# Order of TensorE's work in a tile: the upward expert product before the last group of edge products

## The edit

In each tile of the `tiles` loop, TensorE issues the upward product of the next tile ahead of the third group of edge products of the tile's last batch, instead of behind it.

```diff
                             turn_h(k, j)
                             if n == 2:
                                 graph.multiply(pe, batch + 1, 1, 1 - p)
+                            up(k, j + 1, e_up)
+                            if n == 2:
                                 graph.multiply(pe, batch + 1, 2, 1 - p)
                             else:
                                 graph.multiply(pe, batch, 2, p)
-                            up(k, j + 1, e_up)
                         expert_tiles(pe, k.b, tile)
```

## The program it belongs to

```python
def _bank_residual(x2, Wr, br, W1, b1, W2, b2):
    # ... softmax routing gives expert, gate, keep and slot of each row
    buf = jnp.zeros((e * CAP, d), x2.dtype).at[slot].add(xd)
    buf = buf.reshape(e, CAP, d)
    h = jax.nn.gelu(jnp.einsum('ecd,edf->ecf', buf, W1) + b1[:, None, :], approximate=False)
    out = jnp.einsum('ecf,efd->ecd', h, W2) + b2[:, None, :]
    y = out.reshape(e * CAP, d)[slot]
    return y * (gate * keep.astype(x2.dtype))[:, None]

# later graph layer (the matrix A of the kernel holds its edge weights)
exp_e = jnp.exp(weighting_gate - m)
row_sum = jax.ops.segment_sum(exp_e, src, num_segments=n_nodes)
atten_e = exp_e / (row_sum[src] + 1e-06)
out0 = jax.ops.segment_sum(atten_e[:, None] * Mfeat[dst], src, num_segments=n_nodes)
out1 = jax.ops.segment_sum(atten_e[:, None] * Mfeat[src], dst, num_segments=n_nodes)
```

## Baseline

| | before |
|---|---|
| time, median of 3 runs | 792.24 us (790.42 to 793.28) |
| the profiled execution's own time | 790.7 us |
| its span | 788.8 us |
| TensorE busy | 725.0 us (92%) |
| VectorE busy | 510.3 us (65%) |
| ScalarE busy | 233.6 us (30%) |
| upward products (L1991) | 396.3 to 601.3 us of the span |

### One profiled run, no edit

How to read it: one execution, slowest core, us unless ns; L and a number is a source line. 1 busy time by engine, 2 the same in 40 slices (tenths; PEclk the granted TensorE clock), 3 DMA queues, 4 the chain that set the end, 5 groups by cost and what they waited for, 6 DMA issues and landing times.

```text
span 788.8 us, 13108 instructions
## 1 busy us (share of the span) xinstructions
PE 725.0 (92%) x4069; PEld 528.6 (67%) x4070; DVE 510.3 (65%) x1220; ACT 233.6 (30%) x469; POOL 82.6 (10%) x103
## 2 busy tenths in 40 slices
PE   3989998899999999698899999999999899999698
PEld 2545555685867888455577777677776578877565
DVE  5678887858030846568667787487784666277543
ACT  4511112611313311430022223322325566111440
POOL 8000000000000000617201000130001211000000
PEclk9999999999999999799999999999999899999999
DMA  9920000000030000654547634462223413000002
GB/s 308 405 110 1 1 1 2 1 0 1 1 130 1 1 0 1 208 210 187 208 154 254 207 107 145 124 208 83 80 85 98 147 38 107 1 0 0 27 27 78
DMA packets 39965, 73.82 MB, mean 94 GB/s; under 512 B 3600, under 2 KB 13652, under 8 KB 39659
## 3 DMA queue, kind: packets, MB, share of 16 engines
q1 hardware_dynamic: 35010, 57.18, 21.3%
q0 software_dynamic: 4496, 15.49, 5.8%
q10 hardware_dynamic: 408, 0.50, 0.2%
HBM read 47.65 MB, written 25.51 MB: 93 GB/s over the span
## 4 chain that ended last, share of the span: by engine, by line
PE 36%; DVE 5%; ACT 3%; issue 3%; DMA 2%; DVEq 1%; ACTq 0%
PE PS L1991 7%; PE PS L316 7%; PE PS L2006 6%; PE PS L1676 2%; PE PS L1685 2%; PE PS L2096 2%; PE PS L1980 2%; PE PS L1659 1%; PE PS L2104 1%; PE PS L1637 1%; PE PS L1628 1%; DMA back<-expert_out,slot 1%; PE PS L1999 1%; DMA xg<-routed 1%; PE PS L2109 1%
## 5 line engine op out<-in xcount | busy, mean ns | idle before, releaser
L316 PEld LDWEIGHTS PS<-hot_key_a,hot_w_a 128*128 128x128 bf16 x972 | 72.7, 98 | 29.8 <-issue 20.8
L316 PE MATMUL PS<-hot_key_a,hot_w_a 128*128 128x160 bf16 x972 | 87.6, 233 | 4.9 <-DVE A L273 2.1
L203 DVE TENSOR_TENSOR hot_w_a<-hot_src_a,part 128x768 bf16<-128x768 bf16 x162 | 85.6, 553 | 8.1 <-DVE hot_key_a L196 5.7
L417 PE MATMUL PS<-XT,w_gate 128*128 128x256 f32 x320 | 86.3, 393 | 0.0
L435 PE MATMUL PS<-w_gnn,XT 128*128 128x512 f32 x160 | 78.3, 615 | 2.1 <-DMA w_gnn<-in_gnn_w 2.1
L1991 PE MATMUL PS<-W,xgT 128*128 x272 | 67.4, 392 | 2.0 <-ACT xgT L2253 2.0
L2006 PE MATMUL PS<-W,hT 128*128 x136 | 65.3, 602 | 0.1
L417 PEld LDWEIGHTS PS<-XT,w_gate 128*128 128x128 f32 x320 | 55.6, 193 | 5.6 <-issue 1.4
L316 PEld LDWEIGHTS PS<-hot_key_c,hot_src_c 128*128 128x128 bf16 x324 | 26.1, 99 | 46.1 <-issue 20.7
L1991 PEld LDWEIGHTS PS<-W,xgT 128*128 128x128 f32 x272 | 49.9, 193 | 8.3 <-issue 2.7
L316 PE MATMUL PS<-hot_key_c,hot_src_c 128*128 128x160 bf16 x324 | 41.1, 236 | 8.5 <-DVE hot_key_c L196 7.6
(11 more groups left out here) (284 smaller groups left out, 1267.0 us busy)
## 6 DMA issues: line engine op xcount, KB each, us to landing
routed<-zeros SPq DMA_DIRECT2D x2, 4352.0 KB, 26.5
xg<-routed SPq DMA_DIRECT2D x34, 256.0 KB, 2.8
expert_out<-yo SPq DMA_DIRECT2D x34, 256.0 KB, 2.1
W<-in_W_sp SPq DMA_DIRECT2D x16, 512.0 KB, 8.5
X<-in_x SPq DMA_DIRECT2D x8, 512.0 KB, 6.3
W<-in_W_fq POOLq DMA_DIRECT2D x8, 512.0 KB, 5.1
W<-in_W_fq SPq DMA_DIRECT2D x8, 512.0 KB, 4.5
w_gnn<-in_gnn_w SPq DMA_DIRECT2D x2, 1024.0 KB, 14.7
```

Of the source, the lines that this page charges most:

```text
L203: return dve.tensor_tensor(to.rearrange("p r (m t) -> p r m t", t=2), hot.rearrange("p r (m t) -> p r m t", t=2), pairs(part[:, m, :, :, : ...
L316: mm = pe.matmul(self.bank(i, p)[:, 0:KW], rows[:, r, :], self.hot_key[:, p, r, :], start=(j == 0 and (s == 0 or not self.weighted)), stop ...
L417: m = pe.matmul(PS[4 + g % 2][:, 0:CH], w_gate[l][:, k, g * P:(g + 1) * P], XT[:, k, ds(c * CH, CH)], start=(k == 0), stop=(k == KD - 1))
```

## Measured

New time over old: 1.0055, so slower.

The changed kernel takes 797.74 us (median of 20 runs, 792.21 to 800.63) against 792.37 us for the kernel before, timed in the same way. The ratio is 1.0055, with a 95% interval from 1.0039 to 1.0072: it is slower, by about 3 to 6 us.

A forecast was written before the change was run, and what follows sets the result against it. TensorE and VectorE were taken to run almost in step, TensorE with almost no idle time. To 792 us the prediction added 13 for one-batch tiles (12 to 15) and nothing for two-batch tiles: 805 us, between 798 and 809.

The forecast's parts named there:

- The main cause: One-batch tiles: VectorE's sums and third weighing queue behind the later third edge group, delaying bias, one-hots and next tile's edge group.
- The bias is about 1.15 us later: VectorE in one-batch tiles: bias follows first sum, third weighing and second sum, about 1.15 us later instead of 0.4 us sooner.
- TensorE loses 0.85 to 1.1 us in each of 14 one-batch tiles: Late bias delays the next two-batch tile's edge group, less 0.2 to 0.3 us slack where no wait exists; 12 to 15 us.
- In two-batch tiles I add nothing: VectorE reaches the second batch's first sum only about when its third group would end, so no loss was added.
- The way to the other side: VectorE slack absorbs late sums, earlier upward product removes 0.33 us waits: up to 5 us saved, 787 us; chance of faster 0.05.

## Looking back

### Why the direction was right and the size wrong

**The main cause was forecast and shown.** The third edge group of a one-batch tile now ends after the upward product. VectorE, in order, has to finish two sums and a weighing behind it before it can make the next tile's tables, and TensorE waits for the first weighing with those tables in the two-batch tile: its waits for a weighing rose from 1.6 to 8.8 us. With the new order in one-batch tiles alone the kernel took 797.35 us against 792.42, the whole loss. With half of the upward product moved behind the group, so that the group ends sooner, the waits fell to 1.6 us and the time to 789.13. With the bias moved ahead of the sums the waits stayed at 7.9 us, so the late bias is at most a small part of the cause. The third weighing overwrites what the third group reads, so it would have to wait for that group even without the sum ahead of it; no run tells the two apart.

The loop of the traces, from the first two-batch tile of the first bank to the start of the last downward product but one of the second, shows it without the rest of the kernel (in all six, TensorE's granted clock is at its full level there, 1.00):

| | loop, us | against before | median of the runs, us |
|---|---|---|---|
| before | 198.1 | | 792.4 |
| full change | 204.8 | +6.7 | 797.7 |
| new order in one-batch tiles alone | 205.5 | +7.4 | 797.4 |
| new order in two-batch tiles alone | 196.2 | -1.8 | 789.2 |
| full change, bias ahead of the sums | 202.9 | +4.8 | 794.9 |
| half of the upward product behind the group | 196.9 | -1.1 | 789.1 |

The two halves add up to 5.6 us. The 6.7 us of the full change hold a wait of 0.74 us for a DMA in one tile, which the other five traces do not show there; whether the order has a share in it is not shown.

The Trainium skill, "PSUM — Partial Sum Buffer", section "Engine vs sequencer instructions", says that the queues of ScalarE, VectorE and GpSimd are strictly first in, first out. The trace agrees: in the changed kernel's tile from 562.97 us the bias starts at 564.22, after the second sum at 563.99, though its upward product had made way for the edge group at 562.56.

**The size was wrong.** The prediction was 805 us (798 to 809), 12 to 15 us lost; 4.4 us by the ratio and 5.4 us by the medians came, 6.7 us in the loop. The step that failed most is the price of a one-batch tile, 0.85 to 1.1 us in each of 14; the terms one by one:

- *The bias is about 1.15 us later.* It is 0.94 us later (1.25 against 0.31 us into the tile). I added the durations 0.31, 0.55 and 0.31 us of the two sums and the weighing; in the queue they start 0.24, 0.47 and 0.23 us after one another.
- *TensorE loses 0.85 to 1.1 us in each of 14 one-batch tiles.* Of the 0.94 us, 0.77 us reached the key table, because loads of registers on VectorE's sequencer now ran partly beside the queued vector work (the gap before the key table fell from 1.17 to 1.01 us). Where TensorE waited before, the edge group came 0.77 us later and the two-batch tile grew from 7.22 to 7.92 us; elsewhere slack took about 0.2 us of it, as forecast, and the tile grew from 6.79 to 7.30 us. Over the 12 two-batch tiles in which TensorE then waited the growth was 0.58 us on average. In the other two (the second two-batch tile of the second bank, and its last) the key table came 2.07 us into the tile, early enough, and TensorE did not wait. And one-batch tiles shrank from 5.43 to 5.39 us. So 14 times 0.85 to 1.1 us became 12 times 0.58 us, less 0.6 us.
- *In two-batch tiles I add nothing.* They gain. With the new order there alone the kernel took 789.18 us, 0.33% (0.13 to 0.53%) less than before, and 1.8 us less in the loop: the upward product between the last two edge groups fills a wait of 0.11 us that I had not seen, since it lay inside a row of twelve matmuls that took 1.11 us instead of 0.99. In the full change about 0.05 us per tile of it shows (two-batch tiles of 7.30 and 7.92 us against 7.35 and 7.96 with one-batch tiles alone changed).

**Why the medians show less than the loop.** The two profiled executions differ by 9.6 us of span, 6.7 us of it in the loop; the medians differ by 5.4 us. Outside the loop TensorE's granted clock differs from run to run. Behind the loop it was 0.98 in the trace before and 0.96 in the one after, and that stretch took 187.3 and 190.1 us. Over whole runs, a lower mean clock goes with a longer time. At a mean granted clock of 0.978 the kernel before took 792.9 us (median of 16 of the 23 runs beside the experiments) and the changed kernel 799.3 us (5 of its 20 runs): 6.4 us apart, close to the loop. But 12 of the 20 runs of the changed kernel had 0.980 or more, and only 6 of those 23 of the kernel before, so the medians lie closer together. Why the kernels were granted different clocks stays open.

**The way to the other side** that I named, slack that absorbs the late sums, was partly real (about 0.2 us in seven two-batch tiles and the whole delay in two), but TensorE's waits grew instead of going away.

### What to carry to other kernels

When two products on one engine swap places, ask which of them has the longer line of work behind it on the engine that reads them: here the edge group releases two sums, a weighing and all tables, and the upward product one bias. Price such a queue by the distances between starts in the trace, not by the sum of durations, and carry the delay through the sequencer's own work before charging it to the other engine. Where the same edit acts in two kinds of tile, time them apart: one half cost 7.4 us of the loop here, the other half was worth 1.8 us. And compare runs at the same granted clock, or a stretch of the trace in which it is the same.

### What the runs showed of the hardware

Loading registers from memory is not free on VectorE: in one tile of the changed kernel the load of the edge bases, the register work on them and the load of the expert number took 0.70 + 0.21 + 0.31 us of its sequencer, and the gap in front of the key table was 1.01 us. A short wait can hide in a grouped row: twelve matmuls took 1.11 us where the same twelve without a wait took 0.99. The same kernel took 792.2 to 795.0 us in the five of its 20 runs with a mean granted clock of 0.985, and 798.4 to 800.6 us in the five with 0.978.
